# Moving the softmax exponents one step later, reordering the front of VectorE and ScalarE, and running unread products on TensorE between weight loads

### What is the reference?

```python
def gnn(x, adj):
    mask = (adj > 0).astype(x.dtype)
    agg = mask @ x / maximum(sum(mask, axis=1), 1)
    self_f = x @ W_self + b_self
    nb_f = agg @ W_nb + b_nb
    return relu(concatenate([self_f, nb_f]) @ W_comb + b_comb)

def ffn(x):                       # N = 128 experts, value_weight is (N, 256, 256)
    distances = norm(x[:, None, :] - positions)
    attn = softmax(scales / (distances + 0.1))
    out = einsum('tn,td,nde->te', attn, x, value_weight)
    return out @ out_W.T + out_b

x = x + gnn(layernorm(x), adj)
x = x + ffn(layernorm(x))
```

### Which lines change?

At the front, VectorE computes the moments and scales of the first token group before it spreads the bias columns, the moments of the second group right behind them, and the second group's scales before the bias sum; the count that TensorE waits for goes from 3 to 5 with that order. ScalarE takes the second group's deviations ahead of the first two tiles' high parts. TensorE runs 2 and 3 further products of ones, which nothing reads, behind the turns of the first and of the second weight matrix, beside the 4 at its start; they now go to the bank of the positions.

In the aggregation, the exponents of tiles 0 to 4 go from the end of step 7 to the end of step 8, and with them the step in which the deviation stands first on ScalarE (8 becomes 9) and the step in which VectorE inverts the totals (8 becomes 9). The copy of the mixed experts in the last step goes behind that step's distances and normalized tile. Behind the steps, the exponents of tiles 9 and 10 go ahead of the second plain tile's scaling, and the third plain tile's scaling behind the last weights.

```diff
--- before.py
+++ after.py
@@ -34,7 +34,7 @@
 PLAIN = 3
 SETS = 4
 ADJ_RING = 3
-WARMING = 4
+WARMING = (4, 2, 3)
 REST_LOADS = 3
 GROUP = 4
 MASKS_MADE_AT = (6, 8, 12, 12)
@@ -584,9 +584,9 @@
                 nc.scalar.activation(xT_hi[:, :, tok(t)], halves(turn1_bank[t % 2], rows(t)), ACT.Copy)\
                   .then_inc(xT1_hi, 1)
 
+            deviations(1)
             for t in range(2):
                 high_tokens1(t)
-            deviations(1)
             act.wait_ge(weights_turned, 3)
             pos_ps = pos_bank[:, 0:K * N].rearrange("p (k n) -> p k n", k=K)
             nc.scalar.activation(posT_sq[:], pos_ps, ACT.Square, scale=D ** -0.5).then_inc(weights_act, 1)
@@ -687,7 +687,7 @@
                     act.wait_ge(moments2, s + 1)
                     nc.scalar.activation(std[0:r, s:s + 1], mv[0:r, s, 1:2], ACT.Sqrt, bias=eps[0:r]).then_inc(std2, 1)
 
-                if s == 8:
+                if s == 9:
                     deviation()
                 if s + 2 < TILES:
                     evacuate_mask(s + 2)
@@ -695,21 +695,21 @@
                     turned_tokens(s - 1)
                 if s in (6, 8):
                     high_mixed_tokens((s - 6) // 2)
-                if s != 8:
+                if s != 9:
                     deviation()
-                if s == LAST:
-                    act.wait_ge(v_mixed, 2)
-                    high_mix(1)
                 if s >= 2:
                     distances(s - 2)
                 act.wait_ge(scale2, s + 1)
                 nc.scalar.activation(normed[0:r, s], x_sb[0:r, s], ACT.Identity, scale=rstd[0:r, s:s + 1],
                                      bias=shift[0:r, s:s + 1]).then_inc(norm2, 1)
+                if s == LAST:
+                    act.wait_ge(v_mixed, 2)
+                    high_mix(1)
                 if s == 1:
                     act.wait_ge(weights_turned, 4)
                     nc.scalar.activation(woT[:], out_w_bank.rearrange("p (k n) -> p k n", k=K), ACT.Copy)\
                       .then_inc(weights_act, 1)
-                if s == 7:
+                if s == 8:
                     exponents(0, 5)
                 if s == 9:
                     act.wait_ge(v_in[1], 16)
@@ -727,12 +727,12 @@
             for t in range(5, 9):
                 weights(t)
             high_mixed_tokens(SETS - 1)
-            first_plain(1)
             exponents(9, 10)
             exponents(10, 11)
-            first_plain(2)
+            first_plain(1)
             for t in range(9, TILES):
                 weights(t)
+            first_plain(2)
 
             def current(b, at):
                 nc.scalar.activation(attn_cur[:, b], attn[:, :, at], ACT.Copy).then_inc(attn_cur_made, 1)
@@ -835,15 +835,17 @@
                                                ALU.mult, ALU.mult).then_inc(scale1, 1)
 
 
+            dve.wait_ge(x_in[0], 16)
+            moments(0)
+            scaling(0)
             dve.wait_ge(b_cols_in, 32)
             dve.wait_ge(consts_made, 3)
             for w in range(2):
                 for k in range(K):
                     nc.vector.tensor_scalar(b_rep[:, w, k], ones[:], b_cols[:, w, k:k + 1], None, ALU.mult)\
                       .then_inc(bias_spread, 1)
-            dve.wait_ge(x_in[0], 16)
-            moments(0)
-            scaling(0)
+            dve.wait_ge(x_in[1], 16)
+            moments(1)
             for w in range(2):
                 dve.wait_ge(weights_act, 3 + w)
                 nc.vector.tensor_tensor(w12_lo[:, :, w * D:(w + 1) * D],
@@ -859,12 +861,10 @@
 
             for t in range(2):
                 low_tokens1(t)
-            dve.wait_ge(x_in[1], 16)
-            moments(1)
+            scaling(1)
             dve.wait_ge(weights_mult, 3)
             dve.wait_ge(b_comb_in, 16)
             then(nc.vector.tensor_tensor(bias_bc[:], bias_bank[:, 0:D], b_comb_bc[:], ALU.add))
-            scaling(1)
 
             def make_mask(i):
 
@@ -1026,8 +1026,12 @@
 
             pe.wait_ge(consts_made, 4)
 
-            for _ in range(WARMING):
-                nc.tensor.matmul(bank[7][:, 0:P], ones[:], ones[:], start=True, stop=True)
+
+            def warm(count):
+                for _ in range(count):
+                    nc.tensor.matmul(pos_bank[:, 0:P], ones[:], ones[:], start=True, stop=True)
+
+            warm(WARMING[0])
             for w, (src, arrived) in enumerate(((w_self, w_self_in), (w_nb, w_nb_in))):
                 pe.wait_ge(arrived, 16)
                 for ko in range(K):
@@ -1035,6 +1039,7 @@
                         at = (ko * K + kd) * P
                         last = nc.tensor.transpose(wT_bank[w][:, at:at + P], src[:, kd, ko::K], ident[:])
                 last.then_inc(weights_turned, 1)
+                warm(WARMING[w + 1])
 
             for w in range(2):
                 pe.wait_ge(w_comb_in[w], 16)
@@ -1085,7 +1090,7 @@
                 if u < 2:
                     pe.wait_ge(weights_dve, 2)
                 elif u == 2:
-                    pe.wait_ge(dve_step, 3)
+                    pe.wait_ge(dve_step, 5)
                 elif u == 3:
                     pe.wait_ge(weights_act, 6)
                 else:
```

### Where does the old version spend its time?

How to read it: one execution, slowest core, us unless ns; L and a number is a source line. 1 busy time by engine, 2 the same in 40 slices (tenths; PEclk the granted TensorE clock), 3 DMA queues, 4 the chain that set the end, 5 groups by cost and what they waited for, 6 DMA issues and landing times.

```text
span 1028.8 us, 20505 instructions
## 1 busy us (share of the span) xinstructions
PE 1007.2 (98%) x7183; PEld 939.8 (91%) x7183; DVE 911.2 (89%) x1272; ACT 357.0 (35%) x752; POOL 769.8 (75%) x670
## 2 busy tenths in 40 slices
PE   8997999999999999999999999999999999999997
PEld 6886799999999999999999999999999999999995
DVE  5787799999999999999999999999999999999996
ACT  3666533233333233333233332333332333322321
POOL 3445397787777887777887777877778877778874
PEclk9997899999999999999999999999999999999999
DMA  7420011111011111111110111110111100111001
GB/s 245 163 65 12 10 41 41 41 41 38 24 41 41 41 41 28 33 41 41 41 41 23 39 41 41 41 41 20 41 41 41 41 26 35 41 41 41 20 1 55
DMA packets 23573, 45.66 MB, mean 44 GB/s; under 512 B 1830, under 2 KB 5306, under 8 KB 23556
## 3 DMA queue, kind: packets, MB, share of 16 engines
q1 hardware_dynamic: 22980, 44.39, 14.3%
q10 hardware_dynamic: 576, 1.05, 0.3%
HBM read 44.05 MB, written 1.39 MB: 44 GB/s over the span
## 4 chain that ended last, share of the span: by engine, by line
PE 91%; DVE 4%; POOL 2%; ACT 2%; issue 1%; DMA 1%; ACTq 0%; DVEq 0%; POOLq 0%
PE ps L1147 20%; PE ps L1149 20%; PE ps L1148 20%; PE ps L1129 8%; PE ps L1128 8%; PE ps L1130 8%; POOL x_sb L423 1%; DMA early<-in_L_gnn_W_comb_dram 1%; PE ps L1175 1%; PE ps L1177 1%; PE ps L1044 1%; DVE attn L930 1%; DVE normed L904 1%; PE ps L1096 1%; PE ps L1113 1%
## 5 line engine op out<-in xcount | busy, mean ns | idle before, releaser
L904 DVE SCALAR_TENSOR_TENSOR skip<-ps,attn_cur,skip 128x640 f32<-128x640 f32 x496 | 404.2, 878 | 37.4 <-PE ps L1149 37.4
L904 DVE SCALAR_TENSOR_TENSOR normed<-ps,attn_cur,normed 128x640 f32<-128x640 f32 x496 | 399.5, 875 | 37.4 <-PE ps L1149 37.4
L674 ACT ACTIVATE adj_sb<-ps,attn_cur 128x256 f32<-128x256 f32 x374 | 157.5, 473 | 598.6 <-PE ps L1130 589.4
L395 POOL TENSOR_TENSOR early<-early,adj_sb 128x512 f32<-128x512 f32 x189 | 232.9, 1233 | 161.0 <-ACT adj_sb L674 161.0
L1147 PE MATMUL ps<-v_hi,t_hi 128*128 128x256 f32 x896 | 252.7, 282 | 4.3 <-ACT maskT L602 2.2
L1147 PE MATMUL ps<-y_hi,t_hi 128*128 128x256 f32 x896 | 252.8, 282 | 2.1 <-DVE skip L904 1.5
L1149 PE MATMUL ps<-y_hi,t_lo 128*128 128x256 f32 x896 | 252.1, 281 | 0.0
L1148 PE MATMUL ps<-v_lo,t_hi 128*128 128x256 f32 x896 | 251.8, 281 | 0.0
L1149 PE MATMUL ps<-v_hi,t_lo 128*128 128x256 f32 x896 | 251.5, 281 | 0.0
L1148 PE MATMUL ps<-y_lo,t_hi 128*128 128x256 f32 x896 | 251.3, 280 | 0.0
L1147 PEld LDWEIGHTS ps<-v_hi,t_hi 128*128 128x128 f32 x896 | 168.8, 188 | 11.1 <-ACT maskT L602 2.4
(11 more groups left out here) (149 smaller groups left out, 1366.5 us busy)
## 6 DMA issues: line engine op xcount, KB each, us to landing
v_raw<-_L_ffn_value_weight_dram SPq DMA_DIRECT2D x64, 512.0 KB, 3.7
adj_sb<-in_adj_dram SPq DMA_DIRECT2D x10, 677.0 KB, 4.3
x_sb<-in_x_dram SPq DMA_DIRECT2D x2, 512.0 KB, 6.3
out_dram<-b_rep SPq DMA_DIRECT2D x6, 128.0 KB, 1.7
early<-in_L_gnn_W_comb_dram ACTq DMA_DIRECT2D x2, 256.0 KB, 6.7
adj_sb<-in_adj_dram SPq DMA_DIRECT2D x1, 391.4 KB
early<-in_L_gnn_W_self_dram ACTq DMA_DIRECT2D x1, 256.0 KB, 3.4
early<-in_L_gnn_W_nb_dram ACTq DMA_DIRECT2D x1, 256.0 KB, 4.9
```

The costliest lines, as they stand in the source:

```text
L395: return nc.gpsimd.tensor_tensor(plain_acc[:, t], plain_acc[:, t], scaled[t], ALU.add)
L674: last = nc.scalar.activation(to[:, e].rearrange("p (j c) -> p j c", j=2), src[:, e], ACT.Copy, scale=cols(e))
L904: return nc.vector.scalar_tensor_tensor(a, five_at(q, h, e, r), scalar(r, t, e), a, ALU.mult, ALU.add)
```

### What were the times without the change?

| what | value |
| --- | --- |
| median time of 3 runs | 1031.45 us |
| the profiled execution's own time | 1030.53 us |
| its span | 1028.8 us |
| TensorE busy (PE) | 1007.2 us, 98% |
| VectorE busy (DVE) | 911.2 us, 89% |
| ScalarE busy (ACT) | 357.0 us, 35% |
| GpSimd busy (POOL) | 769.8 us, 75% |
| chain that ended last, by engine | PE 91%, DVE 4%, POOL 2%, ACT 2%, issue 1%, DMA 1% |
| TensorE's granted clock, 40 slices of 25.7 us, in tenths | 9997899999999999999999999999999999999999 |

### Faster or slower?

Change in run time: -0.44%.

The kernel took 1026.86 us (median of 8 runs, 1025.06 to 1028.17) against 1031.33 us before (8 runs, 1029.84 to 1032.72). The ratio is 0.9956, 95% interval 0.9947 to 0.9965: 4.5 us faster. The profiled execution took 1025.82 us, its span is 1024.0 us. Two executions of one kernel differ here by 1 to 3 us, so single traces are read for what waits for what, and the timed medians for what a part is worth.

What follows compares the result with a forecast made beforehand. TensorE was taken to bound the kernel, setting 91% of the chain that ended last. The front's 1.9 us and 4 to 5 us behind it made 6.3 us off: 1025.2 us, between 1021.0 and 1029.0.

Steps and rivals of the forecast that it cites:

- the exponents run a step later: Aggregation: the last mask's copy comes at about 77 us, so TensorE's wait and slow stretch go, 5.5 us.
- The front: First 125 us: unread products give the combined-weight products full pace, about 3.7 us of work in 1.85 us; 1.9 us off.
- a guard: Front: moving bias columns and token moments keeps VectorE and ScalarE from becoming the last thing TensorE waits for; no size given.
- Time saved ahead of the loop should reach the end: Whole kernel: TensorE paces the loop over the experts, so time saved before it should shorten the kernel.
- The slow stretch of TensorE: Aggregation: after the 2.2 us mask wait the granted clock falls to 0.50 for about 7 us; both go, 5.5 us.
- The delay of the token copies: Aggregation, ScalarE: the moved exponents delay the next step's token copies by some 1.7 us.
- a wait for distances that stays: Aggregation: TensorE's 1.9 us wait for distances stays, ends 4 us earlier, with a slow stretch behind it as now.
- The ramp: Behind the aggregation: VectorE's 2.81 us wait goes, TensorE's 1.5 us wait for VectorE mostly stays, later waits of about 0.7 us go.
- TensorE's two waits of 0.51 and 0.17 us: Ramp: later waits, together put at about 0.7 us, were to go.
- The way to be slower: Around 87 and 91 us: two shorter waits hold TensorE at half clock through the ramp, costing some 9 us; about 1034 us.
- Behind the front: Aggregation and ramp together: 4 to 5 us off.

### Why was the prediction right, and where its sum was off?

**The direction was right, and the largest part came from where it was expected: the main cause is that the exponents run a step later.** With the change's front alone the kernel took 1030.89 us (ratio to before 0.9990, 0.9981 to 0.9999). With the front and the exponents of tiles 0 to 4 a step later it took 1027.66 us (0.9965, 0.9951 to 0.9979); these intervals just do not meet. That step is worth (0.9990 - 0.9965) x 1031.4 = 2.6 us of the 4.5 us that the change saved. On ScalarE the copy of the last mask starts at 74.59 instead of 82.83 us, since the exponents, with a table load of 1.28 us before and one behind, no longer stand ahead of it, and TensorE's 2.2 us wait for it is gone. The front with the later copy of the mixed experts, and the exponents in the old place, took 1029.32 us (0.9979, 0.9969 to 0.9988): 1.2 us less than the front alone, with intervals that meet. The parts need not add up, and neither the order in the ramp alone nor the change without its front was run.

**The traces show where the time of the traced executions went.** All kernels pass two like points: the first product of step 9 of the aggregation, and one later product, the same in each, for which TensorE waits for VectorE, here called the release. Times are in us:

| kernel | step 9 | release | between | span | release to end |
| --- | --- | --- | --- | --- | --- |
| before | 77.28 | 110.90 | 33.6 | 1028.8 | 917.9 |
| front alone | 75.12 | 109.52 | 34.4 | 1027.7 | 918.2 |
| front and later copy of the mixed experts | 76.46 | 107.73 | 31.3 | 1026.0 | 918.3 |
| front and later exponents | 75.09 | 106.05 | 31.0 | 1024.2 | 918.2 |
| whole change | 74.99 | 106.15 | 31.2 | 1024.0 | 917.9 |
| whole, without the unread products at the weight loads | 77.46 | 108.59 | 31.1 | 1026.5 | 917.9 |
| whole, front of VectorE and ScalarE in the old order | 79.21 | 110.35 | 31.1 | 1028.2 | 917.9 |
| whole, with unread products in two later waits | 75.36 | 106.14 | 30.8 | 1026.6 | 920.5 |

So in these executions the 4.8 us between before and after are 2.3 us ahead of step 9 and 2.5 us between step 9 and the release.

**The front was given 1.9 us; by the medians about half of it arrived.** The forecast was that unread products between the weight loads let the combined-weight products run at full pace. They did in the trace of the change: 16 instructions in 3.72 us instead of 5.83, and 6.27 without the unread products. The forecast read half pace from 4 instructions per us against 8, which are of unlike shapes; that its 1.9 us came near the 2.1 us of this group is partly luck. The order on VectorE was called a guard and is one: without it TensorE waited 2.02 us for the first normalized tile. But alone the front saved 1.0 us (0.1 to 2.0 by the interval), and the change without the unread products or without the order was only 0.5 or 0.9 us slower than the whole, within the intervals. So by the medians the term is 0.5 to 1.0 us in place of 1.9, though the intervals do not rule 1.9 out.

Why the medians show less than the traces stays open. "Time saved ahead of the loop should reach the end" holds in two traces: without the unread products or without the order the first projection came 2.4 or 4.2 us later than with the whole change, and the release came 2.4 or 4.2 us later too. Both are the slowest execution of their kernel. The lead itself differs between executions: with the same front the 16 products took 4.58 us in the trace with the later copy, and the first projection started at 15.55 instead of 14.09 us. And in one trace a lead is lost on the way, that of the front alone. There TensorE turned the last tile at 94.27 us, 5.5 us earlier than before (99.78): 2.2 us from the front, the rest at full clock where it had been half before. Then it waited 4.49 us for VectorE, and at the release 1.4 us were left. These are the rows of VectorE and of GpSimd there:

```profile
94.39 5.10 DVE L931 CUSTOM_DVE_ANT_0 attn<-attn,scales_bc 128x128 f32<-128x128 f32 x1
99.43 0.08 DVE L931 DVE_READ_ACCUMULATOR2_ANT peak<- 128x1 f32 x1
```

```profile
94.24 2.38 POOL L391 TENSOR_TENSOR y_lo<-v_mix,y_hi 128x1024 fp32r<-128x1024 f32 x1
96.59 1.26 POOL L412 TENSOR_TENSOR t_lo<-early,t_hi 128x512 fp32r<-128x512 f32 x1
97.81 0.72 POOL L417 TENSOR_TENSOR t_lo<-early,t_hi 128x256 fp32r<-128x256 f32 x1
98.49 0.45 POOL L404 TENSOR_TENSOR early<-early 128x128 f32<-128x128 f32 x1
98.90 0.45 POOL L405 TENSOR_TENSOR early<-early 128x128 f32<-128x128 f32 x1
99.43 0.45 POOL L406 TENSOR_TENSOR early<-early 128x128 f32<-128x128 f32 x1
```

The maximum over tile 8, which takes 0.29 us with the whole change and took 1.75 us before, took 5.10 us here, from just behind the start of one GpSimd subtraction to the first gap in GpSimd's run. The Trainium skill says in "SBUF — State Buffer", section "Who interferes with whom", that a VectorE instruction with two SBUF inputs contends with a GpSimd instruction that reads SBUF, that the port pair they share is an exclusive lock, and that the order of issue decides which of the two blocks; this trace agrees, and shows the block to last through five GpSimd instructions in a row. With the mixed experts' copy later, GpSimd starts 0.5 us after the maximum began, and the maximum took 0.29 us.

**The slow stretch of TensorE was counted as a gain of its own; whether it was one is open.** The forecast gave 5.5 us for the mask's wait together with the half clock that followed it, less what the later exponents delay. With the front alone, and with the front and the later copy, the same 2.2 us wait stands in the trace, and the granted clock stays at 1.00 from 80 to 92 us: half clock need not follow that wait. Between step 9 and the release these two kernels took 34.4 us with the maximum of 5.10 us and 31.3 without it, so a stretch as short as that of the change was had once with the exponents and the wait in the old place. How much of the 33.6 us before is half clock, and how much is VectorE held up beside GpSimd (two instructions of 1.78 and 1.75 us there, of 0.2 and 0.3 us elsewhere), no run separates. These two in the kernel before:

```profile
93.98 1.78 DVE L929 TENSOR_SCALAR attn<-attn 128x128 f32<-128x128 f32 x1
...
98.50 1.75 DVE L931 CUSTOM_DVE_ANT_0 attn<-attn,scales_bc 128x128 f32<-128x128 f32 x1
```

In the change itself the clock is worth little: with unread products in two of its waits TensorE kept full clock from 80 to 92 us, the stretch took 30.8 instead of 31.2 us, the wait for VectorE grew from 2.49 to 3.63 us, and the kernel took 1026.84 us, as with the change. The exponents' move brings the last mask's copy some 6 us forward (8.2 us less the front's 2.3), and with it the steps of ScalarE and VectorE behind it; that this, and not the clock, makes it worth 2.6 us is argued and not shown. That 4.4 us were forecast behind the front and 3.5 measured is in part luck, since TensorE's waits did not go but moved: after the change the three longest behind 40 us are of 2.5, 2.5 and 1.8 us, against 2.2, 1.9 and 1.5 before, and half clock still comes twice in the stretch, where the forecast had it once.

**The delay of the token copies was seen, the wait for them was not.** A 1.7 us delay of the next step's token copies was forecast, and with it a wait for distances that stays. That wait is there, 1.75 us until 95.04 us; but ahead of it TensorE waits 2.48 us for the copies themselves, behind exponents and table loads that run until 85.88 us.

**The ramp brought next to nothing.** The last exponents' move did take away VectorE's 2.81 us wait. But VectorE then waits 3.17 us for TensorE, and TensorE's two waits of 0.51 and 0.17 us some 20 us later, which were forecast to go, are in every trace. With the whole change the fourth plain product starts at 113.07 us, with only front and exponents at 113.28: 0.2 us.

**The way to be slower** was that two shorter waits around 87 and 91 us hold TensorE at half clock through the ramp. The first came and was longer, 2.48 us until 86.78; the second came later, 1.75 us until 95.04. The clock fell to 0.50 behind each, at 88 and at 96 us, but it was back at 1.00 from 104 us on, ahead of the ramp. Where half clock did reach into the ramp, with the unread products in two waits, the traced execution took 2.6 us longer from the release to the end.

Behind the front the forecast was 4.4 us, and 3.5 us were measured (0.9990 to 0.9956); with the front's 1.9 against 1.0 us that makes 6.3 forecast and 4.5 measured. What stays open is how much of the front's lead reaches the end with the rest of the change in place: between nothing and 2 us by the intervals, all of it in the two traces.

### What carries over to other kernels?

Before a saved wait or a faster stretch is counted, ask which engine sets the next meeting point: here, with the front alone, TensorE's lead of 5.5 us shrank to 1.4 us at its waits for VectorE. In an in-order engine, look for what stands ahead of the instruction that another engine waits for, and move the work that nobody needs yet, table loads included, behind it. When two engines read the same memory side by side, look at how long one instruction takes in each trace, not at its mean. And before the difference of two traces is taken as the worth of a change, compare each traced execution with the median of its kernel: here they lay from 1.6 us below to 2.1 us above it.

### What did the runs show of the hardware?

- One VectorE instruction with two inputs from SBUF took 0.29 us, or 1.75, 1.78, 2.27 and 5.10 us beside GpSimd instructions; 5.10 us spanned five GpSimd instructions without a pause. In the change the 2.27 us fell to tile 7 (90.19 to 92.46 us, beside a subtraction of GpSimd from 89.90 to 92.31 us).
- Half clock is not a fixed answer to a wait: after 2.2 us of waiting near 80 us TensorE's clock fell to 0.50 (1.2 GHz) in the kernel before and stayed at 1.00 with the front alone and with the front and the later copy of the mixed experts. Behind the wait of 2.02 us at the front it fell as well, to 0.50 from 16 to 18 us, and the bias products took 3.58 instead of 1.89 us.
- The clock column can miss half pace at the start of a program: without the later unread products the 16 combined-weight products took 6.27 us instead of 3.72, and the column shows 1.00 for them, as before the change (5.83 us). There the length of like instructions tells more.
- A table load took 1.28 us, and the next ScalarE instruction started 0.02 us behind it (82.55 us after 81.25 + 1.28). The Trainium skill counts a further 1.38 us for each switch ("ScalarE: Activation LUTs", section "What ACT_TABLE_LOAD costs"); this trace doesn't show it.
